# A decoder layer on eight cores: attention stacks by 0/1 matmuls, attention over all queries at once, a router on unnormalised tokens

### What does this kernel compute?

```
x: (8, 512, 256), context: (8, 64, 256), float32
n = layernorm(x)                                   # self attention, 16 heads of 16
q, k, v = n Wq' + bq, n Wk' + bk, n Wv' + bv
s = q k' / 4;  s[0, -1] = s[-1, 0] = -1e9
x = x + (softmax(s) v) Wo'
n = layernorm(x) * gamma + beta                    # cross attention, 16 heads of 64, 64 keys
x = x + (softmax((n w_q) k_c' / 8) v_c w_out + b_out) * tanh(gate)
n = layernorm(x)                                   # mixture, 16 experts, rank 128
a = entmax15(layernorm(n proj))                    # the router
z = ([n, 1] Win1) * (a C1);   h = gelu(z Wout1')   # 1024 hidden units
x = x + (([h, 1] Win2) * (a C2)) Wout2'
```

### What was edited?

- The stacks are no longer copied by DMA. `qk_hl` holds high and low parts, and matmuls with a 0/1 matrix `select` spread them over two banks (unit SL); ScalarE or VectorE writes two pairs of heads into `st` at once (SE). GpSimd adds the mask rows (MK).
- Scores, exponentials and PV run over all 512 queries for head pairs 0 to 5, and by halves for pairs 6 and 7. There are 8 slots of probabilities instead of 2 of another form.
- Q, K, V and output projections are plain products of unsplit operands. The weights of K and Q are loaded in two parts.
- The router takes the tokens before the third normalisation, turned as they are (RT), and VectorE subtracts mean times column sums (CS).
- Low parts of the second normalised tokens move from VectorE to GpSimd, and so do the high parts of a_cat and of two late weights from ScalarE.
- x and the output are laid out so that a partition holds four consecutive tokens.
- The orders of all engines are new, and dummy matmuls are 7 at the start and none later (before 5, and 6 later).

```diff
-WARM = 5
+WARM = 7
-PX_SLOTS = 2
+E_SLOTS = 8
...
-PARTS = {"QK": 2, "PV": 2, "O": 2, "ZM": 4}
+PARTS = {"QK": 2, "PV": 4, "O": 2, "ZM": 4}
+WIDE = ("SL",)
...
-CLOCK = {("QK", 0, 0): 1, ("AT", 0, 0): 3, ("H", 1, 0): 1, ("Y", 1, 0): 1}
+CLOCK = {}
...
-            def fill_stack(i):
...
-                sp.dma_start((k_st, q_st)[s][:, p, :].bitcast(F32), qk_parts[n][r0:r0 + 2 * DH, s]).then_inc(stack_in[p], 16)
...
-            def by_tokens(y, w, th, tl, q):
-
-                tok = tile_tokens(q)
-                return mm3(y, [(th[:, k, tok], tl[:, k, tok], w_hi[:, w, k, :], w_lo[:, w, k, :]) for k in range(KT)])
+            def by_tokens(y, w, xt, q):
+
+                for k in range(KT):
+                    last = mm(y, xt[:, k, tile_tokens(q)], w_vo[:, w - W_V, k, :], k == 0, k == KT - 1)
+                return last
...
-                last = mm3(y[:, tok], [(w_hi[:, w, k, c], w_lo[:, w, k, c], x1t_hi[:, k, tok], x1t_lo[:, k, tok])
-                                       for k in range(KT)])
+                for k in range(KT):
+                    last = mm(y[:, tok], w_kq[:, j // 2, j % 2, k, :], x1t[:, k, tok], k == 0, k == KT - 1)
...
+            def spread(s, i):
+
+                j = 2 * (i // 2) + s
+                taken(pe, "QK", 0, 2 * j)
+                pe.wait_ge(select_ready, 1)
+                fill(pe, "SL", s, i)
+                y = duo("SL", s, i)
+                for a in range(2):
+                    for e in range(2):
+                        r0 = 2 * DH * (2 * (i % 2) + e)
+                        rows = slice(r0, r0 + 2 * DH)
+                        last = mm(y[:, e, :], select[rows, a, s, :], qk_hl[rows, a, j, :], a == 0, a == 1)
+                last.then_inc(full("SL", s, i), 1)
...
+            def stack_part(s, i):
+
+                filled(act, "SL", s, i)
+                y = duo("SL", s, i)
+                how = {"f": ACT.Identity, "bias": cols[:, C_ONE:C_ONE + 1]} if s == K_SIDE else {}
+                run(st[:, 2 * i:2 * i + 2, s, :], y[:], **how).then_inc(read("SL", s, i), 1)
...
+                if g is None:
+                    last = mm(y, st[rows, p, K_SIDE, tile_tokens(k)], st[rows, p, Q_SIDE, :], True, True)
+                else:
+                    for t in range(2):
+                        last = mm(y[:, HN * t:HN * t + HN], st[rows, p, K_SIDE, tile_tokens(2 * k + t)],
+                                  st[rows, p, Q_SIDE, half_of(g)], True, True)
...
+            def turn_raw(g, t):
+
+                taken(pe, "O", g, 2 * t)
+                turn_width(fill(pe, "RT", g, t), res3, HT * g + t).then_inc(full("RT", g, t), 1)
```

More of the change, by code:

```diff
@@ L143 @@
+    ("MR", 0, 1), ("MR", 0, 2), ("MR", 0, 3), ("MR", 0, 4), ("MR", 0, 5), ("ST", 0, 0), ("ST", 0, 1), ("ST", 1, 0),
+    ("ST", 1, 1),
+)
+EN_DELTA = tuple(22 + 4 * len(tiles) for tiles in GROUPS)
+EN_STEPS = tuple(n + 7 for n in EN_DELTA)
+PER_BANK = tuple(N // (P * len(tiles)) for tiles in GROUPS)
+CLOCK = {}
+PARTS = {"QK": 2, "PV": 4, "O": 2, "ZM": 4}
 OWN_SIGNAL = ("PV", "ZM")
+WIDE = ("SL",)
 BANKS = 8
-COLS = 16
-C_BIAS, C_GAMMA, C_BETA, C_Z1, C_Z2, C_GATE, C_LOW = 0, 4, 6, 8, 9, 10, 11
@@ L152 @@
 W_K, W_Q, W_V, W_O = range(4)
+WHOLE = 3
+MAX_GROUPS = (((0,), (0, 1, 2, 3)), ((1,), (0, 1, 2, 3)), ((2, 3), (0, 1, 2, 3)), ((4, 5), (0, 1, 2, 3)),
+              ((6, 7), (0, 1)), ((6, 7), (2, 3)))
+MX_UNITS = tuple((j, p, t, m) for j, (pairs, tiles) in enumerate(MAX_GROUPS) for p in pairs for t in tiles for m in range(2))
+EX_UNITS = (tuple((p, None, kt, m) for p in range(2 * WHOLE) for kt in range(TT) for m in range(2))
+            + tuple((p, g, kk, m) for g in range(HALVES) for p in range(2 * WHOLE, PAIRS) for kk in range(2) for m in range(2)))
@@ L155, in root, with group_of, used_by, slot_of @@
+PV_UNITS = tuple((c, None, kt) for c in range(WHOLE) for kt in range(TT)) + tuple((WHOLE, g, kk) for g in range(HALVES) for kk in range(2))
+def group_of(p, g):
+    return next(j for j, (pairs, tiles) in enumerate(MAX_GROUPS) if p in pairs and (g is None or HT * g in tiles))
+def used_by(n):
+    p, g, k, _ = EX_UNITS[2 * n]
+    return PV_UNITS.index((p // 2, g, k))
+def slot_of(p, g, k):
+    return EX_UNITS.index((p, g, k, 0)) // 2 % E_SLOTS
 def root(kind, i):
+    if kind == "PV" and i >= TT * WHOLE:
+        return i - i % 2
@@ L264, in build_kernel @@
         c_raw = late[0:6 * E, L_C:L_END].rearrange("p (n m r) -> p n m r", n=2, m=2)
-        wout1_hi, wout1_lo = (w[:, W_K:W_Q + 1].rearrange("p w k f -> p (w k f)") for w in (w_hi, w_lo))
-        win1_hi, win1_lo = (w[:, W_V].rearrange("p k f -> p (k f)")[:, 0:KT * R].rearrange("p (k r) -> p k r", k=KT)
-                            for w in (w_hi, w_lo))
-        z_hi, z_lo = ([w[:, W_V + g, 1, :] for g in range(HALVES)] for w in (w_hi, w_lo))
-        w_f = o_t[:].rearrange("p c n -> p (c n)").rearrange("p (w k f) -> p w k f", w=4, k=KT)
-        banks = [ctx.enter_context(nc.psum_tensor(f"bank{b}", [P, N], F32)) for b in range(BANKS)]
+        split = qk_hl[:].rearrange("p a j n -> p (a j n)")
+        wout1_hi, wout1_lo = split[:, X_1H:X_1H + O], split[:, X_1L:X_1L + O]
+        win1_hi, win1_lo = (split[:, c:c + KT * R].rearrange("p (k r) -> p k r", k=KT) for c in (X_IH, X_IL))
+        z_hi, z_lo = ([split[:, c + P * tiles[0]:c + P * tiles[-1] + P] for tiles in GROUPS] for c in (X_ZH, X_ZL))
+        duos = [ctx.enter_context(nc.psum_tensor(f"duo{b}", [P, 2, N], F32)) for b in range(BANKS // 2)]
+        banks = [duos[b // 2][:, b % 2, :] for b in range(BANKS)]
         bank_full = [sem(f"bank_full{b}") for b in range(BANKS)]
@@ L307, in build_kernel @@
             sem(s) for s in ("x3_hi", "z1g_done", "zh_done", "zl_done", "zm_done", "g2_saved"))
-        en_step = [sem(f"en_step{g}") for g in range(HALVES)]
+        en_step = [sem(f"en_step{m}") for m in range(len(GROUPS))]
         en_sqrt = sem("en_sqrt")
-        place, used, signalled = {}, [0] * BANKS, [0] * BANKS
+        place, freed, signalled, last = {}, [0] * BANKS, [0] * BANKS, [()] * BANKS
         for kind, g, i, b in PE_ORDER:
             if i == root(kind, i):
-                place[kind, g, i] = b, used[b], signalled[b]
-                used[b] += 1
+                mine = (b, b + 1) if kind in WIDE else (b,)
+                before = sorted({last[m] for m in mine if last[m]})
+                freed[b] += 1
+                place[kind, g, i] = b, before, signalled[b], freed[b]
                 signalled[b] += kind not in OWN_SIGNAL
+                for m in mine:
+                    last[m] = (b, freed[b])
         def place_of(kind, g, i):
@@ L323, in bank, with duo @@
             return banks[place_of(kind, g, i)[0]]
+        def duo(kind, g, i):
+            return duos[place_of(kind, g, i)[0] // 2]
         def fill(pe, kind, g, i):
-            b, n, _ = place_of(kind, g, i)
-            if n > 0:
-                pe.wait_ge(bank_taken[b], n)
+            b, before, _, _ = place_of(kind, g, i)
+            for m, n in before:
+                pe.wait_ge(bank_taken[m], n)
             return banks[b]
@@ L519, in value_out @@
                 last.then_inc(full("B", 0, n), 1)
-            def score_max(g, i):
-                h, t = head_tile(i)
-                if g == 0 and i % 4 == 0:
-                    pe.wait_ge(stack_in[h // 2], 16 * 2)
-                rows = slice(S_HEAD * (h % 2), S_HEAD * (h % 2) + S_HEAD)
-                y = fill(pe, "MX", g, i)
-                mm(y[:], q_st[rows, h // 2, tile_tokens(HT * g + t)], k_st[rows, h // 2, :], True, True
-                   ).then_inc(full("MX", g, i), 1)
-            def turn_max(g, c):
-                n = CH * g + c
-                taken(pe, "MX", g, 8 * c + 7)
-                y = fill(pe, "TN", g, c)
-                for t in range(HT):
-                    last = turn(y[0:MX_COLS, P * t:P * t + P], mx[:, n % 2, t, :])
-                last.then_inc(full("TN", g, c), 1)
@@ L539, in score @@
-            def score(g, i):
-                c, kp, r = i // 8, i // 4 % 2, i % 4
-                h = HC * c + r
-                if kp == 0 and r == 0:
-                    pe.wait_ge(maxrow[c], 16 * (g + 1))
-                rows = slice(S_HEAD * (h % 2), S_HEAD * (h % 2) + S_HEAD)
-                y = fill(pe, "EX", g, i)
-                for t in range(2):
-                    last = mm(y[:, HN * t:HN * t + HN], k_st[rows, h // 2, tile_tokens(2 * kp + t)],
-                              q_st[rows, h // 2, half_of(g)], True, True)
-                last.then_inc(full("EX", g, i), 1)
@@ L552, in values, with score_max @@
-            def values(g, i):
-                c, kp = divmod(i, 2)
-                n = 2 * CH * g + i
-                taken(pe, "EX", g, HC * i + HC - 1)
-                if n < 2:
-                    taken(pe, "V", 0, kp)
-                y = bank("PV", g, i) if kp else fill(pe, "PV", g, i)
-                for t in range(2):
-                    for r in range(HC):
```

(253 more changed lines are left out.)

520 lines of the change are left out of this document (241 added, 279 removed), and 150 rows, old and new, of tables (ACT_ORDER, DVE_ORDER, PE_ORDER, POOL_ORDER).

### What does the profiler show before the change?

The page is one execution under the profiler, slowest core; times in us unless marked ns, Lnnn a source line. Parts: engine busy times, 40 slices in busy tenths (PEclk is TensorE's granted clock), DMA queues, the critical chain, the costliest instruction groups (busy, mean ns, idle before and its releaser), DMA issues.

```text
span 157.5 us, 2738 instructions; the slowest of 8 cores (152.8 to 157.5 us)
## 1 busy us (share of the span) xinstructions
PE 143.0 (91%) x972; PEld 104.5 (66%) x972; DVE 101.8 (65%) x272; ACT 85.3 (54%) x172; POOL 37.7 (24%) x47
## 2 busy tenths in 40 slices
PE   5669998991999999999999999999999999899992
PEld 4349766761635556656666676787888876897971
DVE  0361427664667895899926239798989988874202
ACT  3052664380844789988877985735427113561510
POOL 8155051171030000000001139717451513010000
PEclk9975999996559999999999999999999999789999
DMA  4899688987900000000029900000000000000201
GB/s 111 212 332 338 192 199 214 208 213 185 277 9 6 3 1 4 1 0 6 0 63 303 305 38 0 0 4 0 0 0 4 0 4 0 0 0 0 71 0 67
DMA packets 5196, 13.27 MB, mean 84 GB/s; under 512 B 672, under 2 KB 1984, under 8 KB 4544
## 3 DMA queue, kind: packets, MB, share of 16 engines
q1 hardware_dynamic: 5040, 13.09, 29.8%
q10 hardware_dynamic: 144, 0.01, 0.1%
HBM read 8.35 MB, written 0.52 MB: 56 GB/s over the span
## 4 chain that ended last, share of the span: by engine, by line
PE 51%; DVE 13%; SPq 11%; issue 8%; DMA 7%; POOL 5%; ACT 4%; POOLq 0%; DVEq 0%; ACTq 0%
PE bank L426 46%; SPq L398 10%; PE bank L437 5%; DMA o_t<-in_w_qkvo 5%; DMA q_st<-nm 2%; DVE mx L952 2%; POOL w_lo L1187 2%; DVE x1t_lo L872 2%; ACT probs L704 1%; ACT qk_a L704 1%; POOL res L1182 1%; DVE cst L992 1%; DVE wqt L872 1%; DVE xn L889 1%; POOL late L1176 1%
## 5 line engine op out<-in xcount | busy, mean ns | idle before, releaser
L952 DVE TENSOR_REDUCE mx<-bank 128x1 f32<-128x512 f32 x64 | 39.9, 683 | 15.7 <-PE bank L426 15.3
L704 ACT ACTIVATE probs<-bank 128x512 f32<-128x512 f32 x64 | 34.1, 599 | 10.0 <-PE bank L426 9.6
L426 PE MATMUL bank<-q_st,k_st 64*128 64x256 f32 x128 | 19.3, 330 | 3.4 <-DMA q_st<-nm 3.4
L426 PEld LDWEIGHTS bank<-q_st,k_st 64*128 64x128 f32 x128 | 14.0, 201 | 10.1 <-issue 4.7
L426 PE MATMUL bank<-k_st,q_st 64*128 64x512 f32 x64 | 19.2, 473 | 0.7 <-DMA q_st<-qk_a 0.6
L426 PE MATMUL bank<-probs,v_all 128*32 128x256 f32 x256 | 16.9, 384 | 0.1
L1142 POOL TENSOR_TENSOR rstd<-var,consts 128x1 f32<-128x1 f32 x8 | 4.4, 555 | 47.3 <-DVE var L885 47.3
L426 PE MATMUL bank<-b_cat,ctxwk 128*128 128x256 f32 x64 | 15.0, 382 | 0.3 <-ACT ctxwk L704 0.3
L426 PEld LDWEIGHTS bank<-k_st,q_st 64*128 64x128 f32 x64 | 9.2, 198 | 5.8 <-issue 3.2
L426 PEld LDWEIGHTS bank<-b_cat,ctxwk 128*128 128x128 f32 x64 | 11.7, 190 | 1.9 <-ACT ctxwk L704 0.5
L426 PEld LDWEIGHTS bank<-probs,v_all 128*32 128x32 f32 x256 | 7.0, 109 | 6.0 <-issue 1.5
(11 more groups left out here) (151 smaller groups left out, 290.6 us busy)
## 6 DMA issues: line engine op xcount, KB each, us to landing
late<-in_late SPq DMA_DIRECT2D x1, 1680.0 KB, 12.8
ctxwk<-in_ctx_wk SPq DMA_DIRECT2D x1, 1088.0 KB, 11.4
o_t<-in_w_qkvo SPq DMA_DIRECT2D x2, 512.0 KB, 10.3
wqt<-in_wqt SPq DMA_DIRECT2D x1, 1024.0 KB, 13.3
k_st<-qk_a SPq DMA_DIRECT2D x4, 256.0 KB, 4.8
q_st<-qk_a SPq DMA_DIRECT2D x4, 256.0 KB, 4.2
k_st<-probs SPq DMA_DIRECT2D x4, 256.0 KB, 5.1
q_st<-probs SPq DMA_DIRECT2D x4, 256.0 KB, 4.9
```

The lines of the kernel that those rows point to most:

```text
L426: return nc.tensor.matmul(dst, lhs, rhs, start=start, stop=stop, **kw)
L704: return nc.scalar.activation(dst, src, f, **kw)
L952: V.tensor_reduce(mx[:, n % 2, t, col:col + 1], y[:], axis=AX, op=ALU.max).then_inc(read("MX", g, i), 1)
```

### How long did it take before?

| | |
|---|---|
| time, median of 3 | 160.04 us |
| profiled execution: its span | 157.5 us (cores 152.8 to 157.5) |
| TensorE busy | 143.0 us (91%), 972 matmuls |
| VectorE busy | 101.8 us (65%) |
| ScalarE busy | 85.3 us (54%) |
| GpSimd busy | 37.7 us (24%) |
| mean granted TensorE clock, this core | 0.935 |
| maxima on VectorE (`mx<-bank`) | 64 of 0.68 us, first at 22.9, last at 77.6 us |
| exponentials on ScalarE (`probs<-bank`) | 64 of 0.60 us |

### What did the forecast say?

TensorE was taken to bound nearly the whole kernel. From 160.0 us came off 5.5 (stacks), 1.5 (TensorE's work), 2 (start) and 1.5 (tail), giving 149.5 us, range 143.5 to 157.

### Faster or slower?

Change in run time: -10.1%.

The changed kernel takes 143.8 us (143.63 and 143.95) where the kernel before took 159.96: a ratio of 0.899, 95% interval 0.894 to 0.905, or 16 us less.

The account below looks back on a forecast made before the run.

Parts of the forecast that it names:

- the mechanism named for the first 40 us: Up to 40 us: sixteen stack copies on one queue delay the copy of the maxima; TensorE idles, then gets 0.65 clock.
- the term for TensorE's work: Whole kernel: projections save 15.8 us, spreading matmuls add 9.6, turns some 4.5; net about 1.5 us less.
- TensorE bounds the kernel: Nearly the whole kernel: TensorE busy 143.0 of 157.5 us; VectorE next, close to full only in the cross attention.
- 5.5 us for the stacks without the DMA queue: First 40 us and after: stacks made by TensorE save 3.4 us idle and about 2 of 3.5 us low-clock loss.
- 15.8 us less for the projections: Key, query, value, output projections: 32 three-pass products, about 30 us, become two-pass plain products at 14.4 us.
- 9.6 us for the 32 spreading matmuls: Stack filling on TensorE: 32 added matmuls of 512 columns at 0.30 us each, 9.6 us more work.
- twelve more turns: TensorE: eight added raw turns for the router and four of maxima, some 4.5 us more work.
- attention keeps its columns: Attention on TensorE: columns stay the same, so the halved instruction count gives little; no size given.
- Its net of 1.5 us less work: TensorE's work overall: projection savings less added spreading matmuls and turns, about 1.5 us less.
- 2 us to the start: Start of the kernel: weights no longer split before the first projection, 2 us less.
- 1.5 us to the tail: Tail: router no longer waits for the third normalisation, GpSimd takes low parts from VectorE; 1.5 us less.
- The way to 163 us: Middle of maxima: spreading matmuls and evictions hold banks, clock drops, new orders stall; 163 us, chance of slower 0.09.

### Why was the prediction right, and which of its terms were not?

The forecast was 149.5 us, with 143.5 to 157 as its range; measured were 143.8 us, 0.3 us inside the fast end. The direction was right, and so was the mechanism named for the first 40 us: copies on one queue that leave TensorE idle and then at a low clock. The gain was 16.2 us instead of 10.5, several terms were far off, and the term for TensorE's work came out near the truth by luck.

The main cause of the 16 us is that TensorE lost most of its pauses and the stretches at half clock behind them. About half of it comes from the matmul stacks: they took the stack copies, and the first negated maxima that queued behind them, off the one DMA queue. The traces add up as follows. The span of the slowest core fell by 15.3 us (157.5 to 142.2). Time in which TensorE was not busy fell from 14.5 us (157.5 - 143.0) to 8.3 us (142.2 - 133.9): 6.2 us. Its busy time fell by 9.1 us, and nearly all of that is clock. The kernel before had three stretches at half clock, here with the busy time of TensorE first and the granted clock third from the end:

```profile
9.60:16.30 6.70, 6.30 (x27) 5.55 (x27) 2.53 (x7) 3.60 (x9) 3.61 (x4) 0.50 0.98 331
...
37.00:47.05 10.05, 8.15 (x31) 4.64 (x33) 5.16 (x10) 5.01 (x10) 1.27 (x1) 0.50 0.53 151
...
135.90:139.20 3.30, 3.30 (x18) 3.30 (x17) 2.99 (x25) 1.19 (x3) 0.00 (x0) 0.50 0.00 0
```

The first pause before was from 6.3 to 8.9 us, the second from 35.5 to 38.9, and the clock fell in or just behind each; the third stretch had only gaps of half a microsecond ahead of it. 6.30 + 8.15 + 3.30 = 17.75 us of work ran at half clock; at full clock it would have taken half of it, so about 8.9 us were lost (an estimate, as it takes all of that work to scale with the clock). The changed kernel has no such stretch. What is left is 0.2 us: at full clock TensorE's work before and after is the same, 134.1 and 133.9 us. The page "TensorE: Matmul & The Clock Gate" of the Trainium skill (Part 1, HAM oscillation) says that waits for DMA let the array's clock drop back to half, so that the next work starts cold; the second pause of the kernel before, and the two pauses of 5.7 and 6.5 us that came when its stack copies were put back into the changed kernel, agree.

By place, the 15.3 us are these:

- About 8.1 us hang on the stack copies: TensorE's waits of 3.4 us for the copy of the maxima and 0.6 us for a stack copy, and 4.1 us lost in the second stretch at half clock.
- About 5.1 us hang on the start: TensorE waited for the normalised tokens for 3.3 us before and 1.4 after, and 3.2 us were lost in the first stretch. No stack copy had been issued when that stretch began.
- About 1.7 us were lost in the third stretch, 40 us behind the last PV matmul, again with no stack copy near. They do not show in the tail, as said below.

Runs of the changed kernel bear out the first part. With its stacks filled by DMA again and the copies of maxima placed among them, it took 152.4 us instead of 143.8, although the 4.5 us of spreading matmuls were left out; 7 us of gain remained. With the first maxima behind all sixteen copies it took 161.35 us. The kernel before took 160.0 in that series, but this is no proof that the copies cost it 16 us: here they had more weights ahead of them on the queue, and the two pauses for them came to 12.2 us instead of 4.0. With the score matmuls made half as wide, as before, the changed kernel took 144.3 us, so their width is not the cause.

The time is that of the slowest core, and the stretches at half clock differ from core to core: the mean granted clock was 0.935 to 0.967 before (cores 152.8 to 157.5 us) and 0.997 to 1.000 after (140.8 to 142.2). So a part of the gain is that no core is unlucky any more; core 0, the fastest before, gained 11.4 us.

Filling the second pause with dummy matmuls, in the kernel before, kept the clock at 1.00 but gave only 2.3 to 2.9 us, since the dummies ran 3.72 us and the first exponential came 1.3 us later. What helps here is to take away the pause, more than to keep the clock up in it.

Point by point:

- The prediction said that TensorE bounds the kernel, and that the change is worth what it takes from TensorE's work, idle time and low clock. Right, and of the three, idle time and clock make up nearly the whole gain.
- It gave 5.5 us for the stacks without the DMA queue (3.4 of idle time, 2 of clock). The mechanism was right and the size too small: the trace of the kernel before holds 4.0 us of waits and 4.1 us of clock, and putting the copies back cost 8.6 us where the maxima are placed well, 17.6 where they stand behind them. It counted only 2 of the 3.5 us that ten microseconds at 0.65 of the clock lose, and nothing for the stretch at half clock at the start. It had the score maxima start near 17 us and the exponentials near 28; they started at 19.2 and 32.9.
- It counted 15.8 us less for the projections, from 32 products of three passes at 0.35 and 0.31 us a pass. Wrong in sign. Three groups that alternate (high·high, low·high, high·low) were each read by its own busy time. But each matmul's row lasts into the next one's, and a group's busy time counts that overlap once in every group; some of the rows also ran at half clock. The timeline of the kernel before at full clock shows the pitch:

```profile
16.52 0.28 PE L426 MATMUL bank<-x1t_hi,w_hi 128*128 128x256 f32 x1
16.64 0.28 PE L426 MATMUL bank<-x1t_lo,w_hi 128*128 128x256 f32 x1
16.75 0.28 PE L426 MATMUL bank<-x1t_hi,w_lo 128*128 128x256 f32 x1
```

  A new pass every 0.12 us, thus 0.36 us a product. A plain product has two rows and takes 0.45 us: in the changed kernel the first eight of them, 16 rows, run for 3.63 us. So the change added some 3 us here. Plain float32 is the slower form: the page "FP8 and Floating Point Precision" of the Trainium skill (TensorE Precision Notes) counts four passes for it, against the three of the split, and 0.45 against 0.36 us agrees.
- It counted 9.6 us for the 32 spreading matmuls at 0.30 us each. They took 4.5 us, 0.14 each: in the timeline they start in pairs at most 0.03 us apart, the two of a pair on different blocks of 32 rows.
- It put 4.5 us, from no row, on twelve more turns. They took about 1 us.
- It said that attention keeps its columns, so that little comes of it. This step failed. Counted from each matmul's start to the next one's, with half-clock work halved (an estimate), the score matmuls took 27.0 us before and 21.1 after, and PV 16.0 and 15.3. The width is not the reason: with the score matmuls made half as wide, as before, they took 21.2. Two score matmuls, of 64 rows each, can start as a pair, within 0.03 us of each other. In the new order they do so more often, 138 of 144 against 128 of 192, which is the likely reason, though no run tests it. Two cuts of the timeline at full clock show it; three of the kernel before, of which one is alone, take as long as four of the changed one:

```profile
27.89 0.73 PE L426 MATMUL bank<-k_st,q_st 64*128 64x512 f32 x3
```

```profile
22.18 0.73 PE L462 MATMUL duo<-st 64*128 64x512 f32 x4
```

- Its net of 1.5 us less work lies near the measured 0.2 only because misses cancel. Counted the same way, the projections added 3.2 us, the spreading 4.1 and the turns 1.0; the scores gave back 5.9, the dummy matmuls 1.9 and PV 0.7. So if its scores met no more often than before, the changed kernel would have some 6 us more for TensorE to do. No run took the new order away, and that price is an estimate.
- It gave 2 us to the start, where weights are no longer split. The first projection did start 2.0 us earlier, and the stretch at half clock behind it went as well. The two further warming matmuls are part of the change too; with one instead of seven the kernel took 145.4 us. What of this ended the stretch was not taken apart.
- It gave 1.5 us to the tail, from the router and GpSimd. Nothing came: from the last PV matmul to the end both kernels take 62.2 us, with TensorE as busy. The first line is the kernel before, the second the changed one.

```profile
95.30:157.50 62.20, 57.06 (x320) 47.95 (x312) 44.84 (x160) 25.22 (x51) 18.39 (x22) 0.97 0.03 9
```

```profile
80.00:142.20 62.20, 57.24 (x330) 48.11 (x322) 46.24 (x168) 26.08 (x57) 22.81 (x30) 1.00 0.03 10
```

- The way to 163 us, banks held by the spreading matmuls and a new clock drop, did not happen: the clock stayed at 1.00 and TensorE was busy for 39.91 of the 40 us from 10 to 50 us, in which the spreading matmuls run.

Open is how the tail came out even, as the kernel before lost some 1.6 us there to the clock (3.30 us at half clock) and the changed one did not: no run took the router or the low parts apart. The wide PV matmuls and the order over all queries, too, were not isolated.

### What carries over to other kernels?

Where a fixed order of work waits for small copies, look at what stands ahead of them on their queue before looking at the engines: here it was worth 8.6 us to issue a weight load of 1.7 MB behind two copies of a few KB instead of ahead of them, and 9 us to issue two such copies among sixteen stack copies instead of behind them. A pause of the bounding engine costs its length and the slow stretch behind it, so price the two together. And take the cost of a matmul from the distance of two starts in the timeline, never from the busy time of a group that alternates with others.

### What did the runs show of the hardware?

- The clock falls inside the pause and outlasts it: idle from 35.5 to 38.9 us, at half clock from 37.0 to 47.05 us, 8 us of which are full of work.
- A clock that the rows give as 1.00 is not all there is at the start. With one warming matmul instead of seven TensorE was idle for 5.1 us before its first transposes, the granted clock read 1.00 throughout, and 16 identical matmuls took 5.38 us instead of 3.63: they started 0.43 us apart until 13.4 us, then 0.22. The page "TensorE: Matmul & The Clock Gate" of the Trainium skill (Part 1, HAM trace caveats) warns that such events in a trace have been unreliable; these durations agree.
- Score matmuls of 64 rows, and spreading matmuls of 32, can start within 0.03 us of each other; the passes of 128 rows and 256 columns start 0.12 us apart at full clock.
- The sixteen copies of 256 KB between partitions took 3.4 to 6.3 us each to land in the kernel before, and 3.5 to 10.9 us in the changed kernel with the copies of maxima among them and the late weights ahead of the third, while weights were still loading. The four spreading matmuls for one side of two pairs of heads took some 0.56 us (4 x 0.14), and the eviction of their two banks 1.0 to 1.2 us.
